# Expert layer 1 by one level of Strassen's scheme, expert weights split as they are used

## The chip, the core and the metric

The kernel runs on one core of a Trainium2 chip. The metric is device time in microseconds, lower is better. Engines: PE (TensorE matmul), PEld (its weight loads), DVE (VectorE), ACT (ScalarE), POOL (GpSimd), SP (SyncE, whose queue here issues only DMAs).

## What is computed

```python
x = x + tanh(g_xattn) * cross_attention(layernorm(x), ctx)         # 16 x 256 tokens, D = 512, 16 heads, causal
# mixture of experts on xt = layernorm(x) as [N=4096, 512]; E = 8, k = 1024, Di = 2048
scores = softmax(xt @ Wr, axis=-1)
G, idx = top_k(scores.T, k)                                        # every expert picks its 1024 tokens
X_in = xt[idx]
h   = gelu(einsum('ekd,edh->ekh', X_in, W1) + b1)                  # layer 1: 1024x512 @ 512x2048
X_e = einsum('ekh,ehd->ekd', h, W2) + b2                           # layer 2: 1024x2048 @ 2048x512
x = x + tanh(g_ffn) * scatter_add(G * X_e at idx)
```

Everything is float32.

## The kernel before

Three phases follow each other, with a barrier between them: `attention_phase`, `selection_phase` (top-k per expert by a radix search on the bits of the scores) and `expert_phase`. The change touches the last two.

**Exact products out of fp32r.** Every float32 operand of a large matmul is split into `hi` (ACT copies it to fp32r) and `lo` (DVE or POOL subtracts: raw - hi). A product is three matmuls: hi*hi, hi*lo, lo*hi.

**Selection.** DVE runs 15 rounds (`UNROLL` 5): three compares with a sum over 256 scores (L1009), some tiny steps (L1013 to L1027), and one small matmul on PE per round (L1087). While it runs, SP loads all 16 blocks of expert 0's weights, ACT makes their `hi` (L959, L960) and POOL their `lo` (L986, L988), into `ring`: one expert's W1 and W2, split, all in SBUF.

**Experts.** `experts` runs a loop over e = 0 to 6 and then the last expert unrolled. An expert has two passes (`half_`) of 512 tokens. A pass has HB = 16 steps m. In a step PE does `first_layer` of block m+1 (12 matmuls of 128x128 by 128x512 into bank H, L1420) and `second_layer` of block m (4 token tiles x 3 matmuls, L1435, into the four banks Y). ACT applies GELU to H (L1261) and makes `h_hi` (L1264), DVE makes `h_lo` (L1322). In the second pass each step also replaces one block of `ring` by the next expert's: SP `load_block` (L871, L872), ACT `w_high`, DVE `w_low` (L1315, L1316). In the first pass DVE and PE find the next expert's tokens (`find_tokens`, `place_tokens`: 8 pieces). From step 9 (`TURN_AT`) on, the next pass's tokens, gathered by POOL (L1206), are transposed by PE (L1404) and split. At a pass's end ACT and DVE scale the result (L1285, L1369), DVE adds the bias (L1376) and POOL scatters it with an adding DMA (L1228), four of 128 tokens a pass.

Each engine runs its own instruction list in the order written; semaphores are waited for with `wait_ge`, so an instruction that waits holds up all that stands behind it on its engine. SP's list is such a queue too.

Of the kernel before, what the change touches and what calls it, by code (L numbers as in the profile page):

```python
# [14 lines left out]
P = 128  # L15
# [90 lines left out]
def block_program(nc, a, out):  # L106
    ctx = ExitStack()
    with ctx:
# [3 lines left out]
        def sem(name):  # L112
# [753 lines left out]
def load_block(sp, a, raw1, raw2, w_in, e, m):  # L866

    w1 = a["L0_ffn_W1"].rearrange("e (k p) (m h) -> e m p k h", p=P, h=P)
    w2 = a["L0_ffn_W2"].rearrange("e (m p) d -> e m p d", p=P)
    at = m % len(raw1)  # L870
    sp.dma_start(raw1[at][:], w1[e, m]).then_inc(w_in[at], 16)  # L871
    sp.dma_start(raw2[at][:], w2[e, m]).then_inc(w_in[at], 16)  # L872


def selection_phase(nc, a, ident, scores, ring, index, b1, numbers, stored, psum, sem):
# [14 lines left out]
    RAWS = 4  # L890
    part, iota, tile_no, lane = numbers
    with ctx:
# [18 lines left out]
        raw1 = [sb(f"w1_first{p}", [P, KB, P]) for p in range(RAWS)]  # L911
        raw2 = [sb(f"w2_first{p}", [P, D]) for p in range(RAWS)]
# [23 lines left out]
        w_in = [sem(f"w_in_first{p}") for p in range(RAWS)]  # L936
# [4 lines left out]
        w_hi_done, w_lo_done = sem("w_hi_first"), sem("w_lo_first")  # L941
# [549 lines left out]
```

## Time and profile before

| | us |
|---|---|
| median of 3 runs (2435.23 to 2444.76) | 2442.83 |
| profiled execution, span of core 0 | 2449.3 |
| attention | 0 to 874 |
| selection | 875 to 941.5 |
| experts, first product to last product | 957.3 to 2431.4 |
| last scaling, bias, scatter | 2431.4 to 2449.3 |

The profiled execution lies 6.5 us above the median. Its rows are of one execution; a row gives the start or the stretch, the duration, engine, source line and operation. Numbers like x12 are counts.

### The profile page before, as it was taken

The page shows a single profiled execution, that of the slowest core. Times are in us where ns is not written, and L with a number is a line of the kernel's source. Part 1 is how long each engine was busy: PE and PEld are TensorE (multiplying, and loading weights), DVE is VectorE, ACT ScalarE, POOL GpSimd, SP SyncE. Part 2 cuts the span into 40 slices and gives each one's busy share as a digit, 9 for nine tenths or more (in the row PEclk, how much of TensorE's full clock was granted, in tenths as well). Part 3 has the DMA queues.
Part 4 walks back from the last instruction along what each step waited for, and adds up shares of the span by engine and source line. Part 5 has one row for each costly group of instructions (what it writes and reads, how often), then busy time and mean ns, then how long its engine had stood idle before and what let it go on. Part 6 is the DMA issues. An engine that isn't in the chain of part 4 may idle for free.

```text
span 2449.3 us, 38235 instructions
## 1 busy us (share of the span) xinstructions
PE 2310.0 (94%) x12631; PEld 1964.8 (80%) x12631; DVE 953.5 (39%) x2637; ACT 1023.7 (42%) x2005; POOL 440.4 (18%) x391
## 2 busy tenths in 40 slices
PE   6999999999999824999999999999999999999997
PEld 5999999999999813788788788788788788788885
DVE  3455455544555374234234234234234234234111
ACT  3565566555665431244244244234234234234221
POOL 2123322232223162011011011011011011011011
PEclk8899999999999856999999999999999999999998
DMA  4344334433344241033033033033033133133011
GB/s 150 89 134 119 110 109 131 112 110 105 109 131 111 61 156 56 1 96 100 18 95 99 18 95 99 19 95 94 24 90 97 26 87 97 29 86 86 23 18 18
DMA packets 163032, 202.13 MB, mean 83 GB/s; under 512 B 20288, under 2 KB 85968, under 8 KB 162896
## 3 DMA queue, kind: packets, MB, share of 16 engines
q1 hardware_dynamic: 148240, 165.94, 23.1%
q0 software_dynamic: 14656, 34.37, 7.1%
q8 instruction: 86, 1.41, 0.2%
q14 instruction: 50, 0.41, 0.1%
HBM read 116.22 MB, written 33.69 MB: 61 GB/s over the span
## 4 chain that ended last, share of the span: by engine, by line
PE 60%; POOL 0%; DMA 0%; issue 0%; DVE 0%; ACT 0%; DVEq 0%; POOLq 0%
PE bank L1435 30%; PE bank L1420 29%; PE bank L1404 1%; PE bank L1445 0%; DMA xg<-token_rows,picks 0%; POOL out_x L1228 0%; POOL xg L1213 0%; DVE y L1376 0%; DVE xT_lo L1310 0%; ACT xT_hi L1247 0%; DVEq L1120 0%; DVE y L1369 0%; POOL picks L1210 0%; POOLq L1168 0%; DVEq L1375 0%
## 5 line engine op out<-in xcount | busy, mean ns | idle before, releaser
L1261 ACT ACTIVATE h<-bank,b 128x512 f32<-128x512 f32 x256 | 176.0, 688 | 769.9 <-PE bank L1420 769.9
L1322 DVE TENSOR_TENSOR h_lo<-h,h_hi 128x512 fp32r<-128x512 f32 x256 | 177.2, 692 | 785.7 <-ACT h_hi L1264 785.6
L1435 PE MATMUL bank<-w_hi,h_hi 128*128 128x512 f32 x1024 | 416.6, 407 | 0.0
L1420 PE MATMUL bank<-xT_hi,w_hi 128*128 128x512 f32 x1024 | 405.8, 396 | 1.4 <-DVE xT_lo L1310 1.4
L1420 PE MATMUL bank<-xT_lo,w_hi 128*128 128x512 f32 x1024 | 405.6, 396 | 0.0
L1435 PE MATMUL bank<-w_hi,h_lo 128*128 128x512 f32 x1024 | 405.1, 396 | 0.0
L1420 PE MATMUL bank<-xT_hi,w_lo 128*128 128x512 f32 x1024 | 404.9, 395 | 0.0
L1435 PE MATMUL bank<-w_lo,h_hi 128*128 128x512 f32 x1024 | 404.6, 395 | 0.0
L1228 POOL DMA_INDIRECT out_x<-y,picks x64 | 113.6, 1775 | 1188.9 <-DVE y L1376 1174.3
L500 DVE CUSTOM_DVE_ANT_0 E<-bank,mask 128x128 f32<-128x128 f32 (+1 forms) x512 | 162.7, 355 | 241.7 <-PE bank L659 239.4
L1420 PEld LDWEIGHTS bank<-xT_hi,w_hi 128*128 128x128 f32 x1024 | 192.7, 188 | 49.2 <-DVE xT_lo L1310 1.8
L1435 PEld LDWEIGHTS bank<-w_hi,h_lo 128*128 128x128 f32 x1024 | 193.1, 189 | 47.8
L1420 PEld LDWEIGHTS bank<-xT_hi,w_lo 128*128 128x128 f32 x1024 | 192.6, 188 | 46.7
L1420 PEld LDWEIGHTS bank<-xT_lo,w_hi 128*128 128x128 f32 x1024 | 192.8, 188 | 45.8
L1435 PEld LDWEIGHTS bank<-w_lo,h_hi 128*128 128x128 f32 x1024 | 193.1, 189 | 41.5
L1435 PEld LDWEIGHTS bank<-w_hi,h_hi 128*128 128x128 f32 x1024 | 192.4, 188 | 40.4
L474 ACT ACTIVATE ET<-bank 128x384 f32<-128x384 f32 x256 | 124.3, 486 | 218.0 <-PE bank L668 217.7
L1264 ACT ACTIVATE h_hi<-h 128x512 fp32r<-128x512 f32 x256 | 161.8, 632 | 8.2
L1315 DVE TENSOR_TENSOR w_lo<-w_raw,w_hi 128x512 fp32r<-128x512 f32 x112 | 77.5, 692 | 206.2 <-ACT w_hi L1254 206.2
L668 PE MATMUL bank<-ident,E 128*128 128x128 f32 x768 | 135.8, 287 | 15.8 <-ACT E L419 15.7
L1253 ACT ACTIVATE w_hi<-w_raw 128x512 fp32r<-128x512 f32 x112 | 70.8, 632 | 158.0 <-PE bank L1435 158.0
L418 ACT ACTIVATE E<-E,least 128x128 f32<-128x128 f32 x256 | 102.1, 399 | 60.1 <-DVE least L500 56.0
(213 smaller groups left out, 3893.5 us busy)
## 6 DMA issues: line engine op xcount, KB each, us to landing
w_raw<-in_L_ffn_W SPq DMA_DIRECT2D x224, 256.0 KB, 2.9
K_stacked<-KT_hi SPq DMA_DIRECT2D x256, 64.0 KB, 2.2
Q_stacked<-QT_hi SPq DMA_DIRECT2D x256, 64.0 KB, 2.0
token_rows<-rows SPq DMA_DIRECT2D x16, 520.0 KB, 3.1
xin<-in_x SPq DMA_DIRECT2D x16, 512.0 KB, 3.6
cin<-in_ctx SPq DMA_DIRECT2D x16, 512.0 KB, 5.0
K_stacked<-KT_lo SPq DMA_DIRECT2D x128, 64.0 KB, 2.0
Q_stacked<-QT_lo SPq DMA_DIRECT2D x128, 64.0 KB, 2.0
```

The costliest lines, as they stand in the source:

```text
L418: act.activation(E[e][:, 0:P], E[e][:, 0:P], ACT.Exp, bias=least[e][:, 0:1], scale=-1.0)
L474: act.activation(ET[n % 2][:], PT[n % 2][:, 0:3 * P], ACT.Copy).then_inc(et_done, 1)
L500: ins = dve.tensor_tensor_reduce(out=E[e][:, lo:hi], in0=S[e][:, lo:hi], in1=mask[:, (1 - t) * P:2 * P], scale=-SCALE, scalar=-MASKED, op0 ...
L668: ins = pe.transpose(PT[n % 2][:, k * P:(k + 1) * P], E[n % 2][:, k * P:(k + 1) * P], ident[:])
L1228: pool.indirect_dma_start(out=out_rows, out_offset=bass.IndirectOffsetOnAxis(ap=picks[half_][:, t:t + 1], axis=0), in_=y[:, t, :], in_offs ...
L1253: act.activation(ring["w1_hi"][:, m], raw1[m % 2][:], ACT.Copy)
L1261: act.activation(h[m % 2][:], H[m % 2][:, :], ACT.Gelu, bias=b1[:, bass.ds(e, 1), m]).then_inc(h_full, 1)
L1264: act.activation(h_hi[m % 2][:], h[m % 2][:], ACT.Copy).then_inc(h_hi_done, 1)
L1315: dve.tensor_tensor(ring["w1_lo"][:, m], raw1[m % 2][:], ring["w1_hi"][:, m].bitcast(F32), ALU.subtract)
L1322: dve.tensor_tensor(h_lo[m % 2][:], h[m % 2][:], h_hi[m % 2][:].bitcast(F32), ALU.subtract).then_inc(h_ready, 1)
L1420: ins = pe.matmul(H[m % 2][:, :], w, x[:, k, :], start=(at == 0), stop=(at == 3 * KB - 1))
L1435: ins = pe.matmul(Y[t][:, :], x, w, start=(m == 0 and n == 0), stop=(m == HB - 1 and n == 2))
```

## The change

**Layer 1** is done for both halves of the tokens at once, in 8 pairs p of hidden blocks. W1's part for a pair (512 x 256) and the gathered tokens (512 x 1024) are each cut into 2 x 2, and Strassen's scheme (Winograd's form) makes the 2 x 2 result from 7 products instead of 8. A product is 6 matmuls of 128x512 (2 blocks of the inner dimension x 3). The seven write three banks, `ACC`: some add onto a bank that holds an earlier product, after ACT or DVE has read it (`keep_first`, `sum_of` 1 to 5). Four of seven operands on each side are sums, made by DVE (`w1_sum`, four adds of 128x256 per pair; `x_sum`, four of 128x1024 per expert) and split like the others.

**Layer 2** has 32 steps of 12 matmuls (16 of the first half of the tokens, 16 of the second). Steps 0 to 13 stand among the products of pairs 1 to 7, steps 14 to 31 behind them. **No weights are kept**: W1 pairs and W2 rows are loaded and split just before use, W2 twice per expert (`RING` of 3 slots, 2 raw buffers each). `ring` and all weight work of the selection are gone. The results of the second half are finished tile by tile (`layer2_end`). POOL's order per expert is: gather half 0 and half 1 of the next expert, then scatter half 0, half 1.

```diff
-            for m in range(HB):
-                pool.wait_ge(w_hi_done, m + 1)
-                pool.tensor_tensor(ring["w1_lo"][:, m], raw1[m % RAWS][:], ring["w1_hi"][:, m].bitcast(F32),
...
+PRODUCTS = ((R11, B11), (S2, T2), (S1, T1), (R12, B21), (S3, T3), (R22, T4), (S4, B22))
+RING = 3
...
+        ACC = {n: Q[bank] for n, bank in enumerate((0, 1, 2, 0, 1, 1, 2))}
...
         @block.sync
...
+                for p in range(PAIRS):
+                    for s in (2 * p, 2 * p + 1):
+                        sp.wait_ge(w2_ready, STEPS * e + s + 1)
+                        sp.sem_inc(passed)
+                        load_rows(sp, a, raw2, w2_in, e, s + 2)
+                    if p + 2 < PAIRS or not last:
+                        sp.wait_ge(w1_ready, PAIRS * e + p + 1)
+                        sp.sem_inc(passed)
+                        load_pair(sp, a, raw1, w1_in, e + (p + 2) // PAIRS, (p + 2) % PAIRS)
...
         @block.vector
...
+                    if p + 1 < PAIRS:
+                        w1_sum(e, p + 1)
+                    sum_of(n, 1, p)
+                    if p + 1 < PAIRS:
+                        w1_low(e, p + 1, 0)
+                    w2_low(e, 2 * p)
+                    sum_of(n, 2, p)
+                    sum_of(n, 3, p)
+                    h_low(e, 2 * p)
+                    if p + 1 < PAIRS:
+                        w1_low(e, p + 1, 1)
+                    sum_of(n, 4, p)
+                    if p == 0:
+                        gates_of(e, 1)
+                    if not last and p < 4:
+                        find_tokens(e, 2 * p)
+                        find_tokens(e, 2 * p + 1)
+                    if not last and p == 5:
+                        found_tokens(e)
+                    sum_of(n, 5, p)
+                    h_low(e, 2 * p + 1)
+                    w2_low(e, 2 * p + 1)
...
         @block.tensor
...
+            def product(e, p, at):
...
+                if at == 0:
+                    pe.wait_ge(w1_ready, n + 1)
...
+                elif at < 3:
+                    pe.wait_ge(sums, 5 * n + at - 2 + 5)
+                elif at == 3:
+                    pe.wait_ge(first_kept, n + 1)
+                else:
+                    pe.wait_ge(sums, 5 * n + at - 3 + 5)
...
+                for k in range(2):
+                    for l, r in ((hi, x_hi), (hi, x_lo), (lo, x_hi)):
...
+                for p in range(PAIRS):
+                    before, after = 2 * p - 2, 2 * p - 1
+                    product(e, p, 0)
+                    product(e, p, 1)
+                    product(e, p, 2)
+                    if not last and 1 <= p <= 4:
+                        place_tokens(e, 2 * p - 2)
+                        place_tokens(e, 2 * p - 1)
+                    product(e, p, 3)
+                    product(e, p, 4)
+                    if p > 0:
+                        layer2_tiles(e, before, (0, 1))
+                    product(e, p, 5)
+                    if p > 0:
+                        layer2_tiles(e, before, (2, 3))
+                    product(e, p, 6)
+                    if p > 0:
+                        layer2_tiles(e, after, (0, 1, 2, 3))
+                for r in range(HB):
+                    layer2_tiles(e, HB - 2 + r, (0, 1, 2, 3), last)
...
+                layer2_end(e)
```

Two places show how the lists moved. SP's queue in the middle of an expert before, where a load waits for the split that frees its buffer (`w_ready`), two blocks ahead of its use:

```order
L1182 REGISTER_ALU
L871 ISA [waits w_ready]
L871 DMA w1_raw1<-in_L0_ffn_W1 128x4x128
L872 ISA
L872 DMA w2_raw1<-in_L0_ffn_W2 128x512
```

and after, pair 1's turn (the pair's load is of pair 3, the rows are of steps 4 and 5):

```order
L1180 REGISTER_ALU
L874 ISA [waits w2_ready]
L874 DMA w2_raw0<-in_L0_ffn_W2 128x512
L1180 REGISTER_ALU
L874 ISA [waits w2_ready]
L874 DMA w2_raw1<-in_L0_ffn_W2 128x512
L1184 REGISTER_ALU
L868 ISA [waits w1_ready]
L868 DMA w1_raw1<-in_L0_ffn_W1 128x4x256
```

The load of a W1 pair now stands behind two waits for `w2_ready`, the second of which DVE gives with its last instruction of the pair.

DVE's list in a step of the second pass before, which is all that it does per 24 matmuls there:

```order
L1314 ISA
L1315 TENSOR_TENSOR w1_lo<-w1_raw0,w1_hi 128x512 [waits w_hi_next]
L1316 TENSOR_TENSOR w2_lo<-w2_raw0,w2_hi 128x512
L1321 REGISTER_ALU
L1322 TENSOR_TENSOR h_lo0<-h0,h_hi0 128x512 [waits h_hi_done]
```

and after, from the end of pair 0 to the first sum of pair 1:

```order
L1501 TENSOR_TENSOR h_lo1<-h_first1,h_hi1 128x512 [waits h_hi_done]
L1493 TENSOR_TENSOR w2_lo1<-w2_raw1,w2_hi1 128x512 [waits w2_hi_done]
L1460 ISA
L1462 REGISTER_ALU [waits w1_in0]
L1466 TENSOR_TENSOR w_sums<-w1_raw0 128x256 [waits w1_hi_done]
L1467 TENSOR_TENSOR w_sums<-w1_raw0 128x256
L1468 ISA
L1470 TENSOR_TENSOR w_sums<-w_sums,w1_raw0 128x256 [waits w_summed]
L1471 REGISTER_ALU
L1473 TENSOR_TENSOR w_sums<-w_sums,w1_raw0 128x256 [waits w_summed]
L1509 ISA
L1525 TENSOR_TENSOR h_second<-first_product,bank1 128x512 [waits product_done,first_kept]
```

The sum that frees bank 1 for PE now stands behind the wait for the next pair's load (`w1_in`).

## Rows read from the trace of the kernel before

**Rows 1.** The page's first part: busy time, share and instructions of each engine.
```profile
PE 2310.0 (94%) x12631; PEld 1964.8 (80%) x12631; DVE 953.5 (39%) x2637; ACT 1023.7 (42%) x2005; POOL 440.4 (18%) x391
```
**Rows 2.** One expert by windows: us, busy PE, PEld, DVE, ACT, POOL, clock; once-per-expert line.
```profile
1154.00:1339.00 185.00, 185.00 (x836) 147.91 (x835) 62.61 (x101) 66.99 (x108) 23.91 (x19) 1.00 0.27 71
...
L1344 DVE COPY found<-bank x7: 166/168/169, 1013.0 to 2120.0; 128x16 f32<-128x16 f32 x7
```
**Rows 3.** Chain of work and timeline: twelve matmuls; product's last matmul, then ACT.
```profile
1801.19 2.81 PE bank L1435 x12
...
1247.27 0.39 PE L1420 MATMUL bank<-xT_hi,w_lo 128*128 128x512 f32 x1
...
1247.82 0.69 ACT L1261 ACTIVATE h<-bank,b 128x512 f32<-128x512 f32 x1 [1.76 <-PE bank L1420]
```
**Rows 4.** Timeline of the selection: start, us, engine, line, operation, [idle before].
```profile
877.79 0.19 PE L1087 MATMUL bank<-counts,same_expert 128*128 128x3 bf16 x1 [2.04 <-DVE seen L1009]
...
880.17 0.19 PE L1087 MATMUL bank<-counts,same_expert 128*128 128x3 bf16 x1 [2.19 <-DVE seen L1009]
...
884.46 1.27 POOL L986 TENSOR_TENSOR w_lo<-w_first,w_hi 128x512 fp32r<-128x512 f32 x1 [6.95 <-ACT w_hi L960]
...
884.78 0.96 DVE L1013 TENSOR_TENSOR base_steps<-base,steps 128x3 int32<-128x3 int32 x1
...
925.16 0.19 PE L1087 MATMUL bank<-counts,same_expert 128*128 128x3 bf16 x1 [3.48 <-DVE seen L1009]
```
**Rows 5.** Timeline of DVE: splits, a 256-wide add, token search, four bias adds.
```profile
1246.09 0.69 DVE L1315 TENSOR_TENSOR w_lo<-w_raw,w_hi 128x512 fp32r<-128x512 f32 x1 [1.80 <-ACT w_hi L1254]
1246.70 0.68 DVE L1316 TENSOR_TENSOR w_lo<-w_raw,w_hi 128x512 fp32r<-128x512 f32 x1
...
929.08 0.42 DVE L1051 TENSOR_TENSOR taken<-taken,equal 128x256 f32<-128x256 f32 x1
...
1147.72 2.73 DVE L1376 SCALAR_TENSOR_TENSOR y<-b,gate,y 128x512 f32<-128x512 f32 x4
...
1152.17 0.18 DVE L1328 COPY part_now<-part 128x64 bf16 x1
...
1153.74 0.67 DVE L1336 TENSOR_TENSOR slot<-iota,part_now 128x512 bf16<-128x512 bf16 x1
```
**Rows 6.** Timeline: DVE's split frees a raw buffer, SP issues two loads.
```profile
1101.52 0.69 DVE L1316 TENSOR_TENSOR w_lo<-w_raw,w_hi 128x512 fp32r<-128x512 f32 x1
1102.44 0.38 SPq L871 DMA_DIRECT2D w_raw<-in_L_ffn_W  x1
1103.01 0.36 SPq L872 DMA_DIRECT2D w_raw<-in_L_ffn_W  x1
```
**Rows 7.** DMA issues: KB, median us to landing; attention, 1245:1262 (gather), 1149:1160 (scatter).
```profile
xin<-in_x SPq DMA_DIRECT2D x13, 512.0 KB, 3.4
cin<-in_ctx SPq DMA_DIRECT2D x13, 512.0 KB, 5.0
...
w_raw<-in_L_ffn_W SPq DMA_DIRECT2D x6, 256.0 KB, 3.8
...
w_raw<-in_L_ffn_W SPq DMA_DIRECT2D x4, 256.0 KB, 7.2
```
**Rows 8.** PE's gap early in attention; a window: us, PE busy, granted clock, DMA.
```profile
29.34 0.91 PE L717 MATMUL bank<-ident,xn 128*128 128x128 f32 x3 [3.16 <-DVE cT_lo L540]
...
34.00:35.00 1.00, 1.00 (x7) 0.50 0.00 0
```
**Rows 9.** Timeline at the expert phase's start and at the end.
```profile
951.36 1.97 PE L1404 MATMUL bank<-ident,xg 128*128 128x128 f32 x8 [10.46 <-DMA xg<-token_rows,picks]
...
957.27 0.79 PE L1420 MATMUL bank<-xT_hi,w_hi 128*128 128x512 f32 x1 [1.41 <-DVE xT_lo L1310]
...
2431.18 0.40 PE L1435 MATMUL bank<-w_hi,h_lo 128*128 128x512 f32 x1
...
2440.60 1.55 POOL L1228 DMA_INDIRECT out_x<-y,picks  x1 [0.30 <-issue]
```

More of the change, by code:

```diff
@@ L1217, in expert @@
[L1217 to L1233 removed]
+                        in_offset=bass.IndirectOffsetOnAxis(ap=picks_in[th][:, t:t + 1], axis=0)).then_inc(xg_in, 16)
@@ new lines, in layer2, with layer2_wait @@
+            def layer2(e, s, t, n):
+                th, m = divmod(s, HB)
+                x, w = ((h_hi, w2_hi), (h_hi, w2_lo), (h_lo, w2_hi))[n]
+                cols = slice(t * P, (t + 1) * P)
+                return pe.matmul((R, Q)[th][t][:, :], x[s % RING][:, cols], w[s % RING][:, :],
+                                 start=(m == 0 and n == 0), stop=(m == HB - 1 and n == 2))
+            def layer2_wait(e, s):
+                pe.wait_ge(h_ready, STEPS * e + s + 1)
+                pe.wait_ge(w2_ready, STEPS * e + s + 1)
@@ new lines, in layer2_tiles @@
+            def layer2_tiles(e, s, tiles, last=False):
+                if 0 in tiles:
+                    layer2_wait(e, s)
+                for t in tiles:
+                    if s == 0 and t == 0:
+                        pe.wait_ge(x_copied, 8 * e + 8)
+                    if s == HB:
+                        if t == 0:
+                            pe.wait_ge(h_done, 4 * PAIRS * (e + 1) - 3)
+                        elif t < 3:
+                            pe.wait_ge(sums, 5 * PAIRS * (e + 1) + t - 2 + 5)
+                        elif not last:
+                            pe.wait_ge(found_out, e + 1)
+                    for n in range(3):
+                        ins = layer2(e, s, t, n)
+                    if s == HB - 1 and t < STILES - 1:
+                        ins.then_inc(y_full, 1)
+                if STILES - 1 in tiles:
+                    ins.then_inc(step_done, 1)
@@ L1444, in place_tokens @@
                     tok = token[:].rearrange("p t b s v -> p (t b) (s v)")[:, n * TILES + c]
-                    ins = pe.matmul(XB[0][:, 0:NS * 2], slot[n % 2][:, c, :], tok, start=(n == 0 and c == 0),
+                    ins = pe.matmul(Q[3][:, 0:NS * 2], slot[n % 2][:, c, :], tok, start=(n == 0 and c == 0),
                                     stop=(n == PIECES - 1 and c == TILES - 1))
                 ins.then_inc(slot_used, 1)
-            for k in range(KB):
-                turn_tokens(k, 0, k)
```

653 lines of the change are left out of this document (421 added, 232 removed).

## The prediction

> **What bounds the kernel now.** Read first the busy times: PE 94% of the span, DVE 39%, ACT 42% [rows 1]. Shares mislead over phases, so read the windows next: in an expert PE is busy in all of 185 us at full clock, DVE in 62.6 and ACT in 67.0 [rows 2]. The line that runs once per expert starts at 1013.0 and, six experts on, at 2120.0: 184.5 us per expert [rows 2]. Twelve matmuls take 2.81 us, 0.234 each [rows 3]; 768 of them are 179.7, and the 32 transposes and 32 small matmuls are the other 4.8. So the experts are PE's issue time and nothing else; what shortens PE's list shortens the kernel as long as no other engine comes late. The selection is different: PE waits there for DVE.
>
> **What is saved.** Layer 1 goes from 2 x 16 x 12 = 384 matmuls per expert to 8 x 7 x 6 = 336; layer 2 stays at 384. That is 48 x 0.234 = **11.2 us per expert**. The rest of the question is whether the others can feed it.
>
> **A pair of blocks, p = 1 to 7.** I walk the queues, t = 0 at a pair's product 0. PE alone: a product is 1.4 us (6 x 0.234). Products 0 to 3 end at 5.6, product 4 at 7.0, half a layer-2 step 8.4, product 5 at 9.8, half a step 11.2, product 6 at 12.6, a step 15.4; in p = 1 to 4 the eight small matmuls of the token search add 0.4 before product 3. DVE has per pair four adds of 256, and 512 x 12.5 elements of sums and splits. Back to back a 512 takes 0.61 (0.69 till its end), a 256 0.42 till its end and about 0.35 in a row [rows 5]; 1024 is not in the trace: 2 x 0.61 above, 0.61 below, I take 1.14 since the 256 and 512 rows lie on a line of about 0.08 plus 0.53 per 512. Sum: about 9.4 us, plus 1.3 for two pieces of the search (0.61 to 0.67 each). ACT has some 7. Neither fills 15.4; what counts is the order.
>
> Product 4 adds onto bank 1 and needs DVE's sum 1. Ahead of sum 1 in DVE's list stands `w1_sum` of the next pair, which waits for that pair's load, and SP issues this load behind the wait for the `w2_low` that ends DVE's list of the pair before. So there is a ring:
> - `w1_sum`'s four adds 1.56 (the last two each wait for the one before), sum 1 0.69, PE restarts 0.1: 2.35;
> - products 4, 5, 6 and one layer-2 step: 30 matmuls, 7.0;
> - from PE to DVE 0.37 (product's last matmul begins at 1247.27, ACT at 1247.82, 0.55 later, of which 0.23 is the matmul's own slot [rows 3]; I add 0.05);
> - sum 5, `h_low`, `w2_low`: 0.61 + 0.61 + 0.69 = 1.9;
> - DVE's end to SP's first issue: 1102.44 - 1102.21 = 0.23; second issue 0.6 behind it [rows 6];
> - the landing of 512 KB behind 256 KB: 512 KB alone take 3.4, behind another 512 KB 5.0 [rows 7]; nearer the first, 3.5; then 0.15 to wake DVE.
>
> Together **16.1 us per pair against 15.4** of PE's own (15.8 with the search). It runs for the loads used in pairs 1 to 6. Cost: 0.3 in p = 2, 3, 4 and 0.7 in p = 5, 6: 2.3 us per expert. One load meets the next expert's gather, where 256 KB took 3.8 [rows 7] for 2.9 elsewhere: 0.6 more. Bounds: with 2.9 for the landing the ring is 15.5 (cost 0.2), with 5.0 it is 17.6 (cost 10).
>
> In rows 7 the two loads of 512 KB that follow each other, 1 MB, are down some 5.5 us after the first issue (5.0 and the issue between them). A page puts this higher. The Trainium skill, DMA: Bandwidth & Descriptors, Bandwidth, gives 6.15 us of transfer for 1 MB; an estimate by it for the 768 KB here is 4.6 us plus the start of the transfer, about 1 us later than I take, and the ring would be 17.1 and the whole some 47 us longer, 2494. The rows of this kernel speak against that, by their 5.5.
>
> **Pair 0 and pair 1.** Pair 0 has no layer-2 work between its products: PE needs only 7 x 1.4 = 9.8 us while DVE's list is as long and holds the search's start. DVE comes out of the last expert at about 2.4 (splits of x, four bias adds at 2.73 [rows 5]), then `w1_sum`, sum 1 done at 4.5: product 4 is on time. It ends at 7.0, sum 2 runs 7.4 to 8.1, so product 5 starts 1.3 late. Sum 3, `h_low`, `w1_low` take DVE to 10.5, sum 4 to 11.1, gates and the search's start with two pieces (1152.17 to 1153.74, then two slots [rows 5]) to 14.2, sum 5 to 14.9, `h_low`, `w2_low` to 16.1. PE is at product 2 of pair 1 at 13.9 and waits 1.1 for sum 5. Pair 1's product 4 waits for the ring: 16.1 + 0.23 + 0.6 + 3.5 + 0.15 = 20.6, + 2.35 = 22.95, where PE is ready at 18.3: 4.65. Together **7.0 us** per expert. Between 5 (load 2.9, the search overlapped a little) and 9.
>
> **The clock.** That gap of 4.65 us is one that the steady experts do not have now. After 3.16 us without a matmul PE worked on at 1.2 GHz, still so 5 us later [rows 8]. At the start of the experts, behind a longer idle time, the first seven matmuls came 0.43 apart instead of 0.234 (957.27 to 960.4). I take 1.6 us per expert; 0 if the clock holds, 3 if it returns as late as in rows 8.
>
> **Steps 14 to 31.** A step is 2.8 us on PE; DVE needs 1.2 for its two splits, ACT about 1.2. With the x sums and splits (eleven of 1024) the worst steps need 3.5 on DVE, and the steps before have room. The W2 loads have 5.6 us per buffer and need about 2.9 + 0.25 + 1.4. Beside an adding scatter 256 KB took 7.2 us instead of 2.9 [rows 7], and the scatter of half 0 now falls into steps 22 to 28. Three or four loads are late by up to 4; the slack on PE's side is about 3.3 and the eight transposes in there give 0.9 more. I take 0.5 us of waits; from 0 to 4. Transposes and their number are as before.
>
> Sum per looped expert: 7.0 + 2.3 + 0.6 + 1.6 + 0.5 - 11.2 = **+0.8 us**, x7 = +5.6. The last expert has no search (sum 5 of pair 0 at 12.0, `w2_low` ends at 14.1: gaps 1.3 + 4.25, then 5 x 0.7), no gather: 1.3 + 4.25 + 3.5 + 1.6 - 11.2 = -0.5.
>
> **Selection.** Its rounds start 2.38 us apart while POOL is idle (877.79, 880.17); once POOL subtracts, a DVE instruction of 0.16 takes 0.96 [rows 4]. Fourteen intervals take 925.16 - 877.79 = 47.4; at 2.38 they are 33.3, plus 1.0 for two loop ends: **-13.1 us**. POOL's and ACT's weight work has no other reader here. Between -11 and -14.
>
> **Start of the experts.** Before, PE's first product is at 957.27, in effect 958.8 after its cold start. After: eight tiles of tokens instead of four must be there, since PE transposes both halves before product 0. The second gather starts when the first 16 transposes are done (951.36 + 3.9 at 1.97 per 8 [rows 9]), its four issues and landing end at 965.3, 16 cold transposes 969.2, the copies 969.7; then DVE: a sum, a split, two sums and the splits of T1 and T2 in turn to 976.7, on which product 1 waits. Seen from product 4 it is as if pair 0 began at 976.8: **+18.0**, less if the work overlaps better (+14), more if another wait comes in (+21).
>
> **End.** Before, the last scatter is issued at 2440.6, 9.2 us after the last matmul starts [rows 9], as two scales, four bias adds and four issues follow each other. After, tiles are finished 1.4 us apart, scaled and added while PE works; the last issue comes about 3.6 us after PE's end: **-5.6**.
>
> Sum: +5.6 - 0.5 - 13.1 + 18.0 - 5.6 = +4.4 on the span of 2449.3, that is 2453.7; the profiled execution lies 6.5 above the median, so on the median **2447 us**: a saving of 90 us of matmuls that is spent again.
>
> **Rivals.** *(B) The gain stays.* If the pair's load lands within 2.9 us of its issue and the clock holds at pair 1, an expert costs 5 + 0.2 + 0.3 + 0.5 - 11.2 = -5.2, eight of them -42, with the other terms (-0.7) about 2400. For it: loads of 256 KB take 2.9. Against: 512 KB never took less than 3.4, and rows 8. *(C) The steps behind the pairs starve.* Scatter and gather slow the W2 loads, and since ACT and DVE wait in order, one late `w2_high` also holds `h_high`, x and the sums of pair 0; it decides from where two loads in a row on one buffer land later than some 6.5 us. Price: 3.5 more per looped expert in waits and 1 at the next pair 0, +31, to 2478. For it: 7.2 beside a scatter. Against: some 3 us of slack that must be used up first. *(D) The ring is longer than its rows:* every hand-over costs 0.05 to 0.1 more in the loop, where waits go against registers; 0.4 more per pair is 2 to 2.5 per expert, +18, to 2465. *(E) Overlap before product 4 is hidden by something else or the search does not delay sum 5*: product 4 on time in pair 1, -4.65 - 1.6 per expert, 2397; only if SP's order were other than printed.
>
> **How the numbers follow.** Case A, the walk above, 0.40, with its own range 2435 to 2455; B and its partial forms 0.20 (2400 to 2430); C 0.20; D 0.18; E 0.02. Range with 8 in 10: 2418 to 2485. A measurement tells about 0.5%, 12 us, from no change: faster by more than that 0.22 (B, E), slower 0.38 (C, D), within 0.40.
>
> **What would show it.** In the profile after: PE busy below 100% in the experts' windows, about 92%; one gap near 4.7 us per expert ahead of product 4 of pair 1, ended by DVE's sum, behind DVE waiting for the load of W1; gaps of 0.3 to 0.7 in the pairs after; the clock below 1.0 once per expert; rounds of the selection 2.38 apart; last scatter issued some 4 us behind PE's end. The prediction is wrong if DVE never waits for W1's load (B), or if PE's largest waits are for `w2_lo` or `h_lo` in the steps behind the pairs (C).

## The result and the profile after

The changed kernel takes 2485.8 us (median; 2484.0 to 2487.8) against 2443.8 for the kernel before on the same chip: ratio 1.0176 [1.0151, 1.0202]. It is slower by 42 us. The forecast was 2447, the range 2418 to 2485.

The profiled execution took 2484.0 us, its span is 2481.9. Its page, to set beside [rows 1], and one window over six experts with the line that runs once per expert, to set beside [rows 2]:

```profile
PE 2222.7 (90%) x12247; PEld 1900.5 (77%) x12247; DVE 1415.7 (57%) x3429; ACT 1251.4 (50%) x2349; POOL 416.6 (17%) x375
```
```profile
1150.00:2297.20 1147.20, 1051.42 (x4709) 845.96 (x4708) 716.97 (x1176) 573.05 (x909) 150.58 (x121) 0.97 0.35 90
...
L1555 DVE COPY found<-bank x7: 160/160/161, 1053.9 to 2201.3; 128x16 f32<-128x16 f32 x7
```

An expert takes (2201.3 - 1053.9) / 6 = 191.2 us, where it took 184.5 and where 185.3 was forecast. PE is busy for 1051.42 / 6 = 175.2 of them and idle for 16.0, in the mean of the six. Where it idles is seen in the timeline of PE, one expert from its pair 0 to the next one's; only matmuls with idle time ahead of them are shown (start, us, engine, line, operation, [idle before <- who ended it]):

```profile
1151.44 0.50 PE L1683 MATMUL bank<-x_hi,w_hi 128*128 128x512 f32 x1 [0.93 <-DVE h_second L1525]
1153.99 0.50 PE L1683 MATMUL bank<-x_hi,w_hi 128*128 128x512 f32 x1 [0.90 <-DVE h_second L1525]
1160.60 0.50 PE L1683 MATMUL bank<-x_hi,w_hi 128*128 128x512 f32 x1 [0.85 <-DVE h_second L1525]
1169.68 0.79 PE L1683 MATMUL bank<-x_hi,w_hi 128*128 128x512 f32 x1 [5.77 <-DVE h_second L1525]
1188.05 0.50 PE L1683 MATMUL bank<-x_hi,w_hi 128*128 128x512 f32 x1 [0.45 <-DVE h_second L1525]
1204.12 0.50 PE L1683 MATMUL bank<-x_hi,w_hi 128*128 128x512 f32 x1 [0.46 <-DVE h_second L1525]
1221.00 0.50 PE L1683 MATMUL bank<-x_hi,w_hi 128*128 128x512 f32 x1 [1.33 <-DVE h_second L1525]
1236.98 0.50 PE L1683 MATMUL bank<-x_hi,w_hi 128*128 128x512 f32 x1 [0.73 <-DVE h_second L1525]
1255.58 0.50 PE L1683 MATMUL bank<-x_hi,w_hi 128*128 128x512 f32 x1 [3.30 <-DVE h_second L1525]
1329.75 0.47 PE L1693 MATMUL bank<-w_hi,h_hi 128*128 128x512 f32 x1 [0.69 <-DVE w_lo L1493]
```

The ring of the prediction is there. Pair 0 has the first two gaps (products 4 and 5), pair 1 the next two (products 2 and 4), and then product 4 waits once in every pair, 2 to 6. Between 1188.05 and 1204.12 lie 16.07 us, the 16.1 of the walk. This expert is the best of its loop for that: over the seven looped experts pairs 2 and 3 lie 16.07 to 16.95 us apart. In the six of the window product 4 waits 0.8 in the mean of pairs 2, 3 and 5 (0.42 to 1.48), 1.87 in pair 4, 3.04 in pair 6 and 5.48 in pair 1. What stands behind the 5.77 is seen on DVE and SP's queue: DVE's list of pair 0 ends, SP issues the load of pair 2, DVE waits for it, sums, and then comes to sum 1.

```profile
1161.06 0.68 DVE L1493 TENSOR_TENSOR w_lo<-w_raw,w_hi 128x512 fp32r<-128x512 f32 x1
...
1162.65 0.38 SPq L868 DMA_DIRECT2D w_raw<-in_L_ffn_W  x1
...
1167.37 0.42 DVE L1466 TENSOR_TENSOR w_sums<-w_raw 128x256 f32<-128x256 f32 x1 [5.62 <-DMA w_raw<-in_L_ffn_W]
...
1168.95 0.68 DVE L1525 TENSOR_TENSOR h_second<-first_product,bank 128x512 f32<-128x512 f32 x1
```

In pairs 2, 3 and 5 DVE waits 4.53 to 4.57 there (0.23 + 0.6 + 3.5 + 0.15 = 4.5 in the walk), in those of the next experts up to 5.6; at pair 1 it is 5.62, and at pair 6, where the next expert's gather runs, 7.10:

```profile
1253.26 0.43 DVE L1466 TENSOR_TENSOR w_sums<-w_raw 128x256 f32<-128x256 f32 x1 [7.10 <-DMA w_raw<-in_L_ffn_W]
```

The clock comes back late after such a gap, as in [rows 8]: windows of us, busy PE, PEld, DVE, ACT, POOL, granted clock, DMA share, GB/s.

```profile
1169.00:1170.00 1.00, 0.32 (x1) 0.32 (x2) 1.00 (x3) 0.85 (x1) 0.00 (x0) 0.50 0.00 0
1172.00:1174.00 2.00, 2.00 (x6) 1.61 (x5) 1.10 (x2) 0.00 (x0) 0.00 (x0) 0.50 0.50 131
1174.00:1175.00 1.00, 1.00 (x4) 0.76 (x4) 1.00 (x3) 0.51 (x1) 0.00 (x0) 0.63 0.00 0
```

From 1169.7 to 1174.6 PE works at 1.2 GHz. The same happens behind the 3.30 of pair 6 (0.50 from 1257 on), but not in every expert. Behind the gap of pair 1 the matmuls stand 0.43 apart for 2.7 to 5.7 us in all eight experts; behind that of pair 6 they do so in four of seven, and not behind the longest of them (3.50); behind that of pair 4 in two.

The rounds of the selection, against [rows 4], and the end, against [rows 9]:

```profile
871.02 0.19 PE L1073 MATMUL bank<-counts,same_expert 128*128 128x3 bf16 x1 [2.04 <-DVE seen L995]
...
905.26 0.19 PE L1073 MATMUL bank<-counts,same_expert 128*128 128x3 bf16 x1 [2.19 <-DVE seen L995]
...
2468.26 0.39 PE L1693 MATMUL bank<-w_hi,h_lo 128*128 128x512 f32 x1
...
2473.10 1.54 POOL L1223 DMA_INDIRECT out_x<-y,picks_out  x1 [0.31 <-issue]
```

Fourteen intervals take 34.2 us, 13.1 less than before (forecast 13.1). The last scatter is issued 4.8 us behind the last matmul, where it was 9.4.

### The profile page after: what moved, and what is told of

Its sections match the earlier page's. It is cut to its first block, busy times and chain, and to the rows that moved or that the text cites. A ratio compares the mean times of both kernels' runs of the same rounds, so it can differ in the third digit from the quotient of the medians.

```text
span 2481.9 us, 42589 instructions
## 1 busy us (share of the span) xinstructions
PE 2222.7 (90%) x12247; PEld 1900.5 (77%) x12247; DVE 1415.7 (57%) x3429; ACT 1251.4 (50%) x2349; POOL 416.6 (17%) x375
## 4 chain that ended last, share of the span: by engine, by line
PE 31%; DVE 10%; DMA 9%; issue 7%; ACT 2%; DVEq 1%; SPq 1%; POOL 0%; ACTq 0%; POOLq 0%
PE bank L1693 18%; PE bank L1683 12%; DMA w_raw<-in_L_ffn_W 9%; DVE h_second L1525 3%; DVE h_lo L1501 2%; DVE w_lo L1493 2%; DVE h_first L1525 1%; ACT h_first L1333 1%; DVE w_sums L1470 1%; PE bank L1658 1%; ACT h_hi L1310 1%; DVE w_lo L1486 1%; SPq L874 1%; ACT w_hi L1299 0%; DVE x_lo L1432 0%
## 5 line engine op out<-in xcount | busy, mean ns | idle before, releaser
L1683 PE MATMUL bank<-x_hi,w_hi 128*128 128x512 f32 x896 | 368.0, 411 | 124.6 <-DVE h_second L1525 117.9
L1683 PE MATMUL bank<-x_lo,w_hi 128*128 128x512 f32 x896 | 355.9, 397 | 0.0
L1683 PE MATMUL bank<-x_hi,w_lo 128*128 128x512 f32 x896 | 355.7, 397 | 0.0
L1683 PEld LDWEIGHTS bank<-x_hi,w_hi 128*128 128x128 f32 x896 | 172.5, 193 | 189.8 <-DVE h_second L1525 146.0
L1683 PEld LDWEIGHTS bank<-x_hi,w_lo 128*128 128x128 f32 x896 | 172.2, 192 | 37.7
L1683 PEld LDWEIGHTS bank<-x_lo,w_hi 128*128 128x128 f32 x896 | 172.9, 193 | 32.6
L1493 DVE TENSOR_TENSOR w_lo<-w_raw,w_hi 128x512 fp32r<-128x512 f32 x256 | 175.3, 685 | 17.6 <-ACT w_hi L1299 17.4
L1333 ACT ACTIVATE h_second<-h_second,b 128x512 f32<-128x512 f32 x128 | 92.8, 725 | 149.6 <-DVE h_second L1525 149.5
L1223 POOL DMA_INDIRECT out_x<-y,picks_out x64 | 121.2, 1893 | 268.6 <-DVE y L1533 246.9
L1501 DVE TENSOR_TENSOR h_lo<-h_second,h_hi 128x512 fp32r<-128x512 f32 x128 | 88.4, 691 | 101.0 <-ACT h_hi L1310 99.3
```

What stands on the lines that cost most here:

```text
L1223: pool.indirect_dma_start(out=out_rows, out_offset=bass.IndirectOffsetOnAxis(ap=picks_out[th][:, t:t + 1], axis=0), in_=y[:, t, :], in_off ...
L1333: act.activation(tile, tile, ACT.Gelu, bias=b1[:, bass.ds(e, 1), m]).then_inc(h_done, 1)
L1493: dve.tensor_tensor(w2_lo[s % RING][:], raw2[s % 2][:], w2_hi[s % RING][:].bitcast(F32), ALU.subtract).then_inc(w2_ready, 1)
L1501: dve.tensor_tensor(h_lo[s % RING][:], src, h_hi[s % RING][:].bitcast(F32), ALU.subtract).then_inc(h_ready, 1)
L1683: ins = pe.matmul(ACC[at][:, :], l[:, k, :], r[:, x, k, :], start=(at in OPEN and i == 0), stop=(i == 5), skip_group_check=True)
```

## The experiments

All times are medians, each with its ratio to the kernel before, run on the same chip. The time per expert is that of the once-per-expert line; busy and idle time of PE are from one window over six experts.

**The pair loaded first.** SP issues the load of pair p + 2 ahead of the two W2 loads of pair p, not behind them.

```diff
                 for p in range(PAIRS):
+                    if p + 2 < PAIRS or not last:
+                        sp.wait_ge(w1_ready, PAIRS * e + p + 1)
+                        sp.sem_inc(passed)
+                        load_pair(sp, a, raw1, w1_in, e + (p + 2) // PAIRS, (p + 2) % PAIRS)
                     for s in (2 * p, 2 * p + 1):
                         sp.wait_ge(w2_ready, STEPS * e + s + 1)
                         sp.sem_inc(passed)
                         load_rows(sp, a, raw2, w2_in, e, s + 2)
-                    if p + 2 < PAIRS or not last:
-                        sp.wait_ge(w1_ready, PAIRS * e + p + 1)
-                        sp.sem_inc(passed)
-                        load_pair(sp, a, raw1, w1_in, e + (p + 2) // PAIRS, (p + 2) % PAIRS)
```

> The changed kernel, SP's queue alone altered: the load of W1 pair p+2 is issued ahead of the two loads of W2 rows of pair p, so one pair earlier. Theory of the ring (PE's waits ahead of product 4 come from DVE's first sum, held behind the wait for this load): the waits before product 4 in pairs 1 to 6 (5.8 + 0.5 + 0.5 + 1.3 + 0.7 + 3.3 us in a looped expert, 7.2 in the last) and the time at the half clock (about 2.4 per expert) go, the gaps of pair 0 (some 2.8) and 0.7 in the steps behind stay: 2485.8 - 7 x 14.5 - 8.5 = 2376 us, faster than the kernel before. Rival, DVE's list is simply too full beside PE: its waits only change their reason, 2460 to 2486.

Measured: **2337.6 us, ratio 0.9579 [0.9563, 0.9596]**, faster than both kernels, and 38 us under the expectation. An expert takes 172.7 us. The window over its six experts, and all of one expert's gaps on PE:

```profile
1122.00:2158.20 1036.20, 1018.84 (x4708) 831.58 (x4708) 713.84 (x1172) 568.44 (x907) 149.89 (x120) 1.00 0.38 100
```
```profile
1294.83 0.49 PE L1683 MATMUL bank<-x_hi,w_hi 128*128 128x512 f32 x1 [0.47 <-issue]
1300.87 0.50 PE L1683 MATMUL bank<-x_hi,w_hi 128*128 128x512 f32 x1 [0.32 <-DVE h_second L1525]
1303.43 0.50 PE L1683 MATMUL bank<-x_hi,w_hi 128*128 128x512 f32 x1 [0.90 <-DVE h_second L1525]
1310.04 0.50 PE L1683 MATMUL bank<-x_hi,w_hi 128*128 128x512 f32 x1 [0.83 <-DVE h_second L1525]
```

No product 4 waits in pairs 1 to 6 and the clock stays at 1.00. PE is busy for 169.8 us per expert and idle for 2.9. So the ring, and nothing else of the change, cost 18.5 us per expert: 13.1 of idle time and 5.4 of busy time (175.2 against 169.8) for the same matmuls. Of the 5.4 some 4 are the half clock: in the changed kernel it lasts for 8.0 us per expert in the mean of the six, here for nothing. The rest goes to the restarts, of which the changed kernel has ten per expert and this one four: at a gap the matmul ahead counts 0.39 and the one behind it 0.34, where one in the stream takes 0.23. The other surprise is the 169.8 itself: 184.5 - 11.2 = 173.3 was to be had, not 169.8. Seven runs further down look for that.

**Sum 1 ahead of the sums of W1.** The same cure from DVE's side: product 4 no longer stands behind the load.

```diff
-                    if p + 1 < PAIRS:
-                        w1_sum(e, p + 1)
                     sum_of(n, 1, p)
+                    if p + 1 < PAIRS:
+                        w1_sum(e, p + 1)
```

> The changed kernel, DVE's list alone altered: sum 1 of pair p stands ahead of the four adds for pair p+1, which wait for the load. SP's queue is as in the changed kernel. Theory of the ring: in pairs 2 to 6 product 4 no longer waits, since the adds and sum 2 then end before product 5 needs them; in pair 1 the wait moves to product 5, 4.4 us instead of 5.8, and where the gather delays the load 2 us stay. About 5 us less per looped expert, 3 in the last: 2448 us. Rival, DVE too full: sum 2 comes as late as sum 1 did, 2486.

Measured: 2421.5 us, ratio 0.9923 [0.9905, 0.9941], 182.4 per expert. The load is waited for as before, but only product 5 needs DVE. One expert's gaps:

```profile
1145.89 0.50 PE L1683 MATMUL bank<-x_hi,w_hi 128*128 128x512 f32 x1 [1.48 <-DVE h_second L1525]
1152.50 0.50 PE L1683 MATMUL bank<-x_hi,w_hi 128*128 128x512 f32 x1 [0.84 <-DVE h_second L1525]
1162.98 0.61 PE L1683 MATMUL bank<-x_hi,w_hi 128*128 128x512 f32 x1 [4.42 <-DVE h_second L1525]
1242.91 0.50 PE L1683 MATMUL bank<-x_hi,w_hi 128*128 128x512 f32 x1 [1.67 <-DVE h_second L1525]
```

The places were right: nothing in pairs 2 to 5 of this expert, and in the others one or two waits of 0.2 to 1.0. The time is 26 us under the expectation: 6.4 us of PE's idle time went per expert, where 5 were expected, and 2.4 of busy time with it.

**The gather later.** POOL holds the next expert's first gather until the pairs are through.

```diff
                     pool.wait_ge(index_set, e + 1)
+                    pool.wait_ge(h_ready, STEPS * e + HB)
```

> The changed kernel, POOL alone altered: the gather of the next expert's first half waits until step 16's predecessor is split (behind the last pair) instead of starting in pair 5. If the gather's traffic is what makes the wait of pair 6 3.3 us instead of the ring's 0.7, that wait falls to 0.7 and the clock no longer falls there: 3.5 us per looped expert, 2461 us. If the 3.3 us have another cause (DVE's search result, SP): 2486 us.

Measured: 2462.0 us, ratio 1.0091 [1.0072, 1.0110]: as expected, 24 us less than the changed kernel. The gap of pair 6 shrinks, in the expert shown to

```profile
1252.94 0.50 PE L1684 MATMUL bank<-x_hi,w_hi 128*128 128x512 f32 x1 [1.03 <-DVE h_second L1526]
```

That is the least of the six: in their mean the gap is 1.44, where it was 3.04. PE's idle time falls by 1.8 us per expert (16.0 to 14.2) and its busy time by 1.2, and behind pair 6 the clock stays up in all six. So the gather held back is worth 3.0 us per expert; the prediction had 0.6. Some of it lies in pair 4 (1.13 for 1.87), where no gather runs in either kernel; why is open.

**The bias later.** The load of b2 in pair 7 instead of pair 3, to see whether it made the 1.33 of pair 4.

```diff
-                    if p == 3:
+                    if p == 7:
```

> The changed kernel, SP alone altered: the load of the bias rows b2 is issued in pair 7 instead of pair 3, where it follows the W1 load on which the ring hangs. The wait of pair 4 falls from 1.3 us to the 0.5 of its neighbours: 0.8 us per expert, 2480 us. If the 1.3 has another cause: 2486 us.

Measured: 2480.1 us, ratio 1.0167 [1.0145, 1.0188]. The median is the expected one, but the reason is not. Over six experts pair 4 still waits 1.66 in the mean, where it waited 1.87, and pairs 2, 3 and 5 wait 0.86, as before. And in the last expert of the changed kernel, which loads b2 in pair 3 too, pair 4 waits 0.77, as its neighbours do. So b2 is at most a small part of what pair 4 has more than the others; the rest of it is open.

**One pair of eight loaded first.** The load for pair 2 alone moves ahead, to price the gap of pair 1 with what follows it.

```diff
+                    if p == 0:
+                        sp.wait_ge(w1_ready, PAIRS * e + p + 1)
+                        sp.sem_inc(passed)
+                        load_pair(sp, a, raw1, w1_in, e + (p + 2) // PAIRS, (p + 2) % PAIRS)
                     for s in (2 * p, 2 * p + 1):
...
-                    if p + 2 < PAIRS or not last:
+                    if p > 0 and (p + 2 < PAIRS or not last):
```

> The changed kernel with one pair's load of eight (that for pair 2, issued in pair 0) moved ahead of the two W2 loads. It should remove the gap ahead of product 4 of pair 1 (5.8 us) and nothing else; the 0.4 to 0.7 gaps of the pairs behind it stay. If a gap costs its own length and what the prediction booked for the clock there (0.8 of its 1.6), 6.6 us per expert, x8: 2433. If half clock after that gap lasts for the 5 us that the trace shows, it costs 2.5 more, 8.3 us per expert, x8: 2419.

Measured: 2421.1 us, ratio 0.9918 [0.9897, 0.9940].

```profile
1139.00:2238.20 1099.20, 1036.60 (x4712) 835.64 (x4711) 714.57 (x1172) 571.75 (x908) 150.43 (x121) 0.99 0.36 94
```

An expert takes 183.2 us, 8.0 less than in the changed kernel: 5.5 of idle time (16.0 to 10.4) and 2.5 of busy time (175.2 to 172.8). That is close to the second case of the expectation, 5.8 and 2.5. The walk had 4.65 for the gap and 1.6 for the clock.

**POOL busy in the selection.** "Pair loaded first" with 16 subtractions on POOL, on scratch tiles.

```diff
             pool.tensor_copy(lane[:], lane_i[:]).then_inc(consts, 1)
+            pool.memset(busy_in[:], 1.0).then_inc(made, 1)
+            pool.wait_ge(made, 8)
+            for m in range(16):
+                pool.tensor_tensor(busy_out[:, m], busy_in[:, 0], busy_in[:, 1], ALU.subtract)
```

> 'Pair loaded first' with 16 subtractions of 128x512 on POOL at the start of the selection, on scratch tiles that nothing reads: POOL's part of what the kernel before did there, without its ACT passes and loads. If POOL beside DVE is what stretched the rounds of the kernel before (13.1 us over its 16 subtractions, 0.8 each), this gives +13: 2350, with the rounds 3.2 apart while POOL runs and 2.38 after. If ACT's passes or the loads stretched them: 2337 to 2340 and rounds 2.38 apart.

Measured: 2346.2 us, ratio 0.9615 [0.9589, 0.9641], 9 us more than without. Timeline of POOL, of PE's rounds and of DVE's small addition in them:

```profile
862.36 19.60 POOL L981 TENSOR_TENSOR busy_out<-busy_in 128x512 f32<-128x512 f32 x16
...
865.17 0.18 PE L1079 MATMUL bank<-counts,same_expert 128*128 128x3 bf16 x1 [3.33 <-DVE seen L1001]
868.84 0.18 PE L1079 MATMUL bank<-counts,same_expert 128*128 128x3 bf16 x1 [3.48 <-DVE seen L1001]
...
868.69 1.05 DVE L1005 TENSOR_TENSOR base_steps<-base,steps 128x3 int32<-128x3 int32 x1
```

A round takes 3.67 us while POOL subtracts and 2.37 after, and the addition that takes 0.16 alone takes 1.05. POOL beside DVE is shown as the cause. The Trainium skill, SBUF — State Buffer, Who interferes with whom, has the mechanism: a DVE instruction with two SBUF inputs contends with a GpSimd instruction that reads SBUF. These rows agree: the addition reads two tiles. The expectation had 13, by a wrong count: the kernel before makes not 16 but 32 such subtractions (L986 and L988, 16 each), back to back from 884.5 to 923.6, and its rounds beside them are the same 3.67:

```profile
921.50 0.18 PE L1087 MATMUL bank<-counts,same_expert 128*128 128x3 bf16 x1 [3.48 <-DVE seen L1009]
...
922.35 1.25 POOL L988 TENSOR_TENSOR w_lo<-w_first,w_hi 128x512 fp32r<-128x512 f32 x1
```

The 16 lengthen six rounds by 7.1 us in the trace, the 32 the whole by 13.1: 0.44 and 0.41 us each. ACT's passes and the loads, which this run has not, add nothing that shows.

**Where the weights lie.** In the experts of "pair loaded first" matmuls follow each other 0.2268 us apart, in the kernel before 0.2338 (means of start to start over four stretches, restarts left out). The instructions are the same, the places of their operands in SBUF are not. In the changed kernel the x, W and h pieces all begin at the same remainder of 1024 bytes (896). In the kernel before W begins 224 bytes short of x and 352 short of h (modulo 1024). Seven runs put unused bytes between them and change nothing else. In the kernel before:

```diff
+        sb("pad", [P, 8])
         ring = {n: sb(n, shape, F32R) for n, shape in (
...
+        sb("pad_behind", [P, 8])
         index = sb("index", [P, EXPERTS, TOPK // P], U32)
```

> The kernel before with 32 unused bytes per partition in front of the resident W1/W2 pieces and 32 behind them: nothing else moves. In the kernel before these pieces begin 32 bytes past a multiple of 64 in each partition, in the changed kernel all of PE's operands begin at a multiple of 64; and its matmuls follow each other 0.2336 us apart, against 0.2269 in the changed kernel and in 'pair loaded first'. If the place of the pieces is the cause, the interval falls to 0.227 here too, 768 x 0.0067 = 5.1 us per expert, x8 = -41 us: 2400. If the interval belongs to something else of that program (its matmul stream without a break, the banks it writes), the time stays at 2440 and the interval at 0.2336.

> The kernel before with 96 unused bytes per partition in front of the resident W1/W2 pieces and 32 behind, so that pieces, x and h all begin at a multiple of 128. The run with 32 bytes had put all of them at 64 past a multiple of 128: interval of matmuls 0.2311, time unchanged at 2441. If a multiple of 128 is what counts (all of the changed kernel's operands lie so, interval 0.2268), this gives 0.227 and 2442 - 41 = 2400. If the place is not the cause in this program, 0.2336 or 0.231 and 2440.

The second has 24 words in place of the first 8. In "pair loaded first" a pad of 8 words (then 32, then 64) ahead of `w1_hi` and one ahead of `h_hi`, or 16 words ahead of `x_hi`, which moves all operands together:

```diff
+        sb("pad_before", [P, 8])
         w1_hi = [sb(f"w1_hi{n}", [P, 7, 2, P], F32R) for n in range(2)]
...
+        sb("pad_behind", [P, 8])
         h_hi = [sb(f"h_hi{n}", [P, SLOTS], F32R) for n in range(RING)]
```

> 'Pair loaded first' with the W1 and W2 pieces that PE reads moved 32 bytes up in each partition, x and h where they were: the counterpart of the run above. If the place is the cause, the interval goes from 0.2269 to about 0.2336: 720 x 0.0067 = 4.8 us per expert, +39 us: 2376. If not, 2337 as before the shift.

> 'Pair loaded first' with all of PE's expert operands (x, W1, W2 and h pieces) moved up by 64 bytes, their distances unchanged. If a multiple of 128 is what counts: interval 0.2311 as in the run before with 32 bytes, 720 x 0.0043 = 3.1 us per expert, +25: 2362. If only the distances between the operands count: 2337 and 0.2268.

The expectation of the first says that nothing else moves; what lies behind the second pad does, by 64 bytes, and its distances are the table's. These four fit no grid: the two on a multiple gained little, and the one moved off it by 64 kept its interval. The theory then became one of distance, and the next run tests it in the kernel before with 8, 200 and 224 words ahead of W, x and h:

> The kernel before with unused bytes such that all that PE reads in the experts (W1/W2 pieces, x, h) begins at the same remainder of 1024 (704), as in the changed kernel (896). So far: same remainder, interval of matmuls 0.2267; W1 256 apart from x, 0.2287; W2 384 apart from h, 0.2328; 32, 224 and 352 apart, 0.233 to 0.234. If the distance of what PE streams from what it loads as weights decides, the interval is 0.227 here: 2441 - 768 x 0.0067 x 8 = 2400. If it is the 64-byte grid alone, as in the two runs before with multiples of 64 and 128: 2434 to 2441.

> 'Pair loaded first' with the W1 and W2 pieces moved by 128 bytes against x and h: on the grid of 128, but apart. If distance decides: interval between 0.2287 and 0.233, +12 to +34: 2350 to 2371. If the grid decides: 2337 and 0.2267.

> As the last, moved by 256 bytes. If distance decides: 0.2287, 720 x 0.002 x 8 = +12: 2349. If the grid decides: 2337 and 0.2267.

| kernel | W against x / h, bytes | interval, us | us per expert | time, us | ratio |
|---|---|---|---|---|---|
| before | 224 / 352 | 0.2333 / 0.2343 | 184.5 | 2441 | 1 |
| multiples of 64 | 256 / 384 | 0.2288 / 0.2328 | 182.7 | 2440.7 | 1.0000 [0.9984, 1.0016] |
| multiples of 128 | 256 / 384 | 0.2291 / 0.2327 | 182.6 | 2434.1 | 0.9969 [0.9947, 0.9991] |
| before, one remainder | 0 / 0 | 0.2266 / 0.2288 | 180.1 | 2420.2 | 0.9928 [0.9904, 0.9953] |
| pair loaded first | 0 / 0 | 0.2268 / 0.2267 | 172.7 | 2337.6 | 0.9579 [0.9563, 0.9596] |
| all moved by 64 | 0 / 0 | 0.2268 / 0.2267 | 172.8 | 2343.9 | 0.9598 [0.9576, 0.9621] |
| W moved by 32 | 32 / 32 | 0.2333 / 0.2325 | 176.1 | 2371.4 | 0.9721 [0.9695, 0.9747] |
| W moved by 128 | 128 / 128 | 0.2330 / 0.2331 | 176.3 | 2368.3 | 0.9724 [0.9694, 0.9755] |
| W moved by 256 | 256 / 256 | 0.2267 / 0.2266 | 172.7 | 2339.8 | 0.9601 [0.9571, 0.9630] |

(Intervals of layer 1 / layer 2, where both neighbours are of that layer, good to about 0.0005. The kernel before ran beside each: 2440.1 to 2441.8. The distances are W's to x / to h, whichever begins first.) Four windows over six experts: W moved by 128, W moved by 256, then the kernel before and the kernel before with one remainder:

```profile
1118.00:2175.80 1057.80, 1042.49 (x4709) 832.20 (x4709) 714.74 (x1172) 568.06 (x907) 150.06 (x120) 1.00 0.37 98
```
```profile
1121.00:2157.20 1036.20, 1018.55 (x4706) 830.82 (x4705) 714.12 (x1171) 567.82 (x906) 150.00 (x120) 1.00 0.38 100
```
```profile
1140.00:2247.00 1107.00, 1107.00 (x4993) 885.91 (x4992) 373.45 (x601) 401.90 (x648) 140.68 (x108) 1.00 0.27 71
```
```profile
1140.00:2220.60 1080.60, 1080.05 (x4993) 884.39 (x4992) 372.50 (x598) 402.22 (x648) 144.04 (x109) 1.00 0.27 72
```

The same matmuls keep PE busy for 1042.5 us or for 1018.6, by the distance of W from x and h alone. In the changed kernel's code 0 and 256 are fast and 32 and 128 slow; a common shift does nothing to the interval. That is shown. The expectation for 256 had missed it: it took 0.2287 over from the kernel before. In the kernel before it holds in direction: the interval falls as the distances come to 256 and to 0. But 256 gives 0.229 there, 0.2267 here, and the timed medians fall by 1, 7 and 21 us where the profiled executions' experts fall by 14, 15 and 35 (41 were expected of the last). For the first of the three its trace shows where they went: its selection takes 61.3 us for 47.4, 13.9 more, since one of DVE's small additions waits there until POOL is through with all its subtractions, at 906.3:

```profile
886.79 19.54 DVE L1015 TENSOR_TENSOR base_steps<-base,steps 128x3 int32<-128x3 int32 x1
```

The other two took 46.9 and 48.0 in the executions profiled, which lay 9 and 14 us under their own medians; whether their other executions had such a wait was not traced. That, and the mechanism of the distance, is open.

**Search one pair later, and sum 1 first**, on "pair loaded first", for the gaps that it has left.

```diff
-                    if not last and p < 4:
-                        find_tokens(e, 2 * p)
-                        find_tokens(e, 2 * p + 1)
-                    if not last and p == 5:
+                    if not last and 1 <= p < 5:
+                        find_tokens(e, 2 * p - 2)
+                        find_tokens(e, 2 * p - 1)
+                    if not last and p == 6:
...
-                    if not last and 1 <= p <= 4:
-                        place_tokens(e, 2 * p - 2)
-                        place_tokens(e, 2 * p - 1)
+                    if not last and 2 <= p <= 5:
+                        place_tokens(e, 2 * p - 4)
+                        place_tokens(e, 2 * p - 3)
```

> 'Pair loaded first', with the token search one pair later (DVE's part in pairs 1 to 4 and 6, PE's in 2 to 5) and sum 1 ahead of the sums of W1. In 'pair loaded first' pair 0 has gaps on PE of 0.32 before product 4, 0.90 before product 5 and, in pair 1, 0.83 before product 2. The walk gives the search 3.1 us of DVE between sum 4 and sum 5 of pair 0: without it the 0.83 goes, and the 0.32 with the other order. With 0.1 of restart each: 1.35 us per expert, x8: 2327. If DVE in pair 1 to 4 now comes late instead, the gaps move there and the time stays at 2337.

Measured: 2336.1 us (2327.6 to 2338.5), ratio 0.9568 [0.9546, 0.9590]; not told apart from 2337.6. The 10 us that were expected are not shown. In the trace an expert does take 171.1 instead of 172.7, and product 5 of pair 0 is the one product that still waits for DVE (1.40 in place of 0.32 + 0.90 + 0.83). The attention phase, which no edit here touches, ended between 861 and 874 us in the profiled executions of these kernels; that spread is as large as what this step is worth. By their traces this version has the shortest experts of all that were tried.

## Why the prediction was wrong

**Right: the mechanism and the place.** The ring (16.1 forecast; 16.07 at best), the places of its gaps, product 5 and product 2 (1.3 and 1.1; 0.90 and 0.85), the selection (13.1; 13.1), the landing behind W2's load where nothing disturbs it (4.5 from DVE's end to DVE's restart; 4.53 to 4.57). The walk fits the last expert best, which has no search and no gather and stands behind the loop: gaps of 0.99 and 4.60 for 1.3 and 4.25, then five of 0.57 to 0.77 for 0.7. The figure of the Trainium skill, DMA: Bandwidth & Descriptors, Bandwidth, by which the ring would have been 17.1, asks for gaps of 1.3 to 1.7. Pairs 2, 3 and 5 of the looped experts have 0.8 in the mean, where the walk has 0.3 to 0.7: between the two, and single landings reach the page's.

**Wrong: "Sum per looped expert: ... = +0.8 us".** Measured +6.7 (191.2 - 184.5), 47 us over seven experts where 5.6 were booked. By its terms, in means of the six experts of the window:

- *Pair 0 and pair 1, 7.0.* Measured 0.92 + 0.90 + 0.85 + 5.48 = 8.15. "Product 4 is on time" failed: DVE's list of pair 0 began late, since behind the bias adds DVE stands idle for 1.7 to 2.1 us at the turn of the expert loop, waiting for nothing that the profile shows. The last expert stands behind the loop, in the same code written out. There the adds follow the bias adds at once, and product 4 is on time:

```profile
1339.67 0.47 DVE L1466 TENSOR_TENSOR w_sums<-w_raw 128x256 f32<-128x256 f32 x1 [1.74 <-issue]
...
2291.35 2.73 DVE L1533 SCALAR_TENSOR_TENSOR y<-b,gate,y 128x512 f32<-128x512 f32 x4
2294.00 0.41 DVE L1466 TENSOR_TENSOR w_sums<-w_raw 128x256 f32<-128x256 f32 x1
```

  The Trainium skill, Runtime: NRT & Kernel Launch, Instruction fetch mechanics, says that a taken branch out of the loaded instructions waits for a fetch. The idle time fits that, as it comes at the turns of the loop and not behind it; no run here took the loop away. And the load of pair 2 landed a us later than the others (5.62 against 4.55 of waiting). Why is open.
- *The ring's gaps and the gather, 2.3 + 0.6.* Measured 0.70 + 0.73 + 1.87 + 1.10 + 3.04 = 7.44. The gather is a large part: 1.8 of idle time by the run with the gather held back. "256 KB took 3.8 for 2.9 elsewhere" priced a load of half the size; the 512 KB behind 256 KB were hit for 2.5 (7.10 against 4.55 in the expert shown). Pair 4 has 1.6 more than the walk; half of that goes with the gather held back, and its cause is open. The three others have 0.4 more each, since DVE waits 4.5 to 5.6 for their loads and not always 4.5.
- *The clock, 1.6.* Measured 5.4 more busy time per expert with the ring than without: some 4 of half clock, the rest in the restarts, which the walk booked at nothing but 0.1 in the ring. Half clock stands behind pair 1 in every expert and behind pairs 4 and 6 in some; behind pair 1 it lasts up to 5.7 us. [Rows 8] said "still so 5 us later"; the step took half of it for one gap and called 3 the far end. The term was mis-sized by two and a half times, the busy time as a whole by more than three.
- *Steps 14 to 31, 0.5.* Measured 0 to 0.69, 0.3 in the mean. Right.
- *What is saved, 11.2.* The version without the ring shows 14.7 (184.5 - 169.8) of busy time. 48 x 0.234 supposed that the other 720 matmuls keep their interval. It fell by 0.0070 us, since the new tiles lie better against each other; 720 x 0.0070 = 5.0, of which 3.5 are left in the busy time: the four restarts that this version has cost about 1.1 of the rest. This error hid 3.5 us per expert of the others.

0.8 + 5.6 (idle time, 16.0 for 10.4) + 3.8 (busy time of clock and restarts, 5.4 for 1.6) - 3.5 = 6.7.

**The other terms, small.** Start +14.6 for +18.0: from the selection's last round to pair 0 of the second expert, less the longer expert. Last expert and end together -8.6 for -6.1; for the end before, the prediction read 9.2 us where [rows 9] give 9.4. The attention phase, which is the same code, was 6.8 us shorter in the profiled execution than in that of before. With +46.5 for seven experts and -13.1 for the selection: 32.6 on the span, as measured (2481.9 - 2449.3). On the medians it is 42, since the profiled execution of the kernel before was a long one and that of the changed kernel was not.

**The rivals.** C had nearly the size, 2478, and the wrong place: no `w2_lo` or `h_lo` wait above 0.7 behind the pairs. D, "the ring is longer than its rows", came in part: its 0.4 more per pair is what pairs 2, 3 and 5 have, by later landings and not by hand-overs. The larger part is pairs 1, 4 and 6 and the clock. Each was bounded alone; but a longer landing makes both the gap and the clock's loss, so their far ends come together.

## What to carry to other kernels

- Walk an in-order DMA queue as part of the ring that it closes. Two waits in SP's list in the other order, with the same bytes and the same arithmetic, were 148 us, three and a half times the loss of the whole change.
- Price a gap on PE with the half clock behind it: 5.5 us of waiting cost 8.0 here. The gaps of 0.3 to 0.9 that "pair loaded first" has left kept the clock at 1.00.
- When a change lays out tiles anew, the interval of untouched matmuls may change. Compare busy time per matmul first; a pad of some bytes is the test.
- Read a loop over all its turns. The gaps of pair 4 are 1.33 to 2.41 in the seven looped experts, and half clock follows the gap of pair 6 in four of them; one expert alone shows neither range.

## What was not expected of the hardware

- The distance in SBUF between what PE streams and what it loads as weights moved its rate by 2.3%: 1042.5 us of busy time against 1018.6 for the same 4706 to 4709 instructions, with 128 bytes against 256; 32 was as slow as 128. The Trainium skill, TensorE: Matmul & The Clock Gate, Wait — 56ns, not 53.3ns?, gives 215.7 ns from start to start for 512 columns. These fp32r matmuls are not at that: 227 ns in the mean with the good distances, 233 to 234 with the bad.
- A small DVE addition of two SBUF tiles can wait for a whole queue of POOL's: 19.54 us beside subtractions that follow each other 1.23 us apart, where it takes 0.16 alone and mostly 1.05 beside them.
- DVE's 1.7 to 2.1 us of idle time at the turns of the expert loop, and 0.2 to 0.8 of PE's at most of them; none ahead of the last expert, which stands behind the loop.
- The attention phase of one and the same code ended anywhere from 861 to 878 us, so one profiled execution carries some 8 us to either side that belong to no edit.
